# Gate and up products of a ternary feed-forward layer, two tiles at a time with seven block products for eight

## The edit

Three things change.

1. Gate and up work on two tiles at a time. The hidden row of 1024 and a chunk of 1024 output columns are split in 2x2 blocks, and seven block products stand for eight: 7 x 8 matmuls of 512 columns for a chunk of gate and up over two tiles. ScalarE copies three of the seven results out of PSUM, VectorE adds three more to the copies, SiLU and the product with up run by blocks of 512 columns, the latter mostly on GpSimd. The sums of the activations (`x_sums`) are made on VectorE.
2. The combined weight blocks for this (eight per chunk, 512 KB each with gate and up together) and for down are made by GpSimd during the second sequence's attention (`combine_blocks`, 38 calls there and ten in the first gate and up phase), where before only down's were made, at the start of the feed-forward layer. The blocks that don't stay in SBUF are streamed through seven slots of 512 KB, 18 for gate and up and 8 for down for every two tiles.
3. The residual rows `x2` go out to DRAM and come back before the output is formed. Normalizing and rounding the hidden rows move from VectorE to GpSimd, as do two of down's four sums. The order on TensorE is gate and up of pair p, then down of pair p - 1.

The diff, cut to its core:

```diff
-    w8_scr = dscr("w8_scr", [2, 128, 32768], FP8)
-    wd_scr = dscr("wd_scr", [7, 128, 4096], BF16)
+    gu_scr = dscr("gu_scr", [4, 8, 128, 2048], BF16)
+    wd_scr = dscr("wd_scr", [8, 128, 4096], BF16)
+    x2_scr = dscr("x2_scr", [NTILE, 128, E], F32)
...
+    def group(m):
+        q, x = divmod(m, 3)
+        return ("G", "U", "D")[x], q
+    def quantized_piece(c):
+        m, e = divmod(c, 2)
+        kind, q = group(m)
+        if kind == "D":
+            return 2, 2 * q + e
+        return (0, 1)[kind == "U"], 4 * (2 * (q % 4) + e) + q // 4
+    combined_at, stored_at = {}, {}
+    for m in range(48):
+        kind, q = group(m)
+        x = 8 + 20 * (2 * m + 1) // 3
+        if kind != "D" or q < NDC:
+            combined_at[x + 6] = m
+        stored_at[x + (11 if kind != "D" or q < NDC else 6)] = m
+    def combine_blocks(engine, own, b11, b12, b21, b22, t1, t2, t3, t4,
+                       done):
+        own.count(engine.tensor_tensor(t1, b12, b11, ALU.subtract,
+                                       saturate=False))
+        own.count(engine.tensor_tensor(t3, b22, b12, ALU.subtract,
+                                       saturate=False))
+        own.settle(engine)
+        own.count(engine.tensor_tensor(t2, b22, t1, ALU.subtract,
+                                       saturate=False))
+        own.settle(engine)
+        engine.tensor_tensor(t4, b21, t2, ALU.subtract,
+                             saturate=False).then_inc(done, 1)
...
+                    if s == 1 and x in combined_at:
+                        m = combined_at[x]
+                        gpsimd.wait_ge(t_q, 2 * m + 2)
+                        combine_blocks(
+                            gpsimd, gown,
+                            *(w8[m % 3][:, 512 * b:512 * (b + 1)]
+                              for b in (0, 1, 2, 3, 4, 5, 6, 7)), t_T)
+                        combined += 1
...
+    phases = [("GU", 0)]
+    for p in range(1, NP2):
+        phases += [("GU", p), ("D", p - 1)]
+    phases += [("D", LAST)]
+    ring = []
+    for kind, p in phases:
+        if kind == "GU":
+            ring += [("GU", p, n, i) for n in range(1, 4)
+                     for i in range(1, 7)]
+        else:
+            ring += [("D", p, i, h) for i in range(2, 6) for h in range(2)]
+    ring_index = {unit: m for m, unit in enumerate(ring)}
+    resident0 = {0: 0, 2: 1, 3: 2, 4: 3, 5: 4, 6: 5, 7: 6}
...
+            def reload(p, e):
+                need(sync, f_out[e], 16 * p)
+                sync.wait_ge(f_spill[e], 16 * (p + 1))
+                sync.dma_start(out=osb[:, E * e:E * (e + 1)],
+                               in_=x2_scr[2 * p + e]).then_inc(
+                                   f_back[e], 16)
...
-            def gate_up(t):
-                if t % 2 == 1 and t + 1 < NTILE:
-                    project(t + 1)
-                tensor.wait_ge(f_xqT[t % 2], 16 * (t // 2 + 1))
-                for Q in range(4):
-                    u = 4 * t + Q
-                    for x, ps, wsb, free, done in (
-                            (0, psG, w8g, f_gate, f_g_ps),
-                            (1, psU, w8u, f_gup, f_u_ps)):
-                        if t == 0:
-                            tensor.wait_ge(f_w_in[2 * Q + x], 16)
-                        need(tensor, free, u)
-                        for k in range(8):
-                            for n in range(2):
-                                a = INNER * k + 1024 * Q + 512 * n
+            def gate_up(p):
+                for n in range(4):
+                    u = 4 * p + n
+                    for i, (name, y, first, blk_) in enumerate(products7):
+                        unit = ("GU", p, n, i)
+                        if p == 0:
+                            if n == 0 and i in (0, 1, 2, 3, 6):
+                                tensor.wait_ge(
+                                    f_w_in[(0, 1, 2, 2, 1, 2, 1)[i]], 16)
+                            if n > 0 and i == 0:
+                                tensor.wait_ge(f_chunk_in, 32)
+                        if unit in ring_index:
+                            m = ring_index[unit]
+                            tensor.wait_ge(r_in[m % NRING],
+                                           16 * (m // NRING + 1))
+                        if n == 0 and i == 0:
+                            tensor.wait_ge(f_xqT[0], 16 * (p + 1))
+                        if n == 0 and i == 2:
+                            tensor.wait_ge(x_sum, p + 1)
+                        weights = gu_weights(p, n, i)
+                        for w in range(2):
+                            if i == 0:
+                                need(tensor, w_add[w], 3 * u)
+                            elif i == 1:
+                                need(tensor, (f_silu, f_last)[w],
+                                     (4, 1)[w] * u)
+                            elif i == 2:
+                                tensor.wait_ge(w_copy[w], 3 * u + 1)
+                            elif i == 3:
+                                tensor.wait_ge(w_add[w], 3 * u + 1)
+                            elif i == 4:
+                                tensor.wait_ge(w_copy[w], 3 * u + 2)
+                            elif i == 5:
+                                tensor.wait_ge(w_copy[w], 3 * u + 3)
+                            else:
+                                tensor.wait_ge(w_add[w], 3 * u + 2)
+                            for j in range(4):
+                                a = 2048 * w + 512 * j
                                 mm = tensor.matmul(
-                                    out=ps[:, 512 * n:512 * (n + 1)],
-                                    lhsT=xqT[t % 2][:, 128 * k:
-                                                    128 * k + 128],
-                                    rhs=wsb[:, a:a + 512],
-                                    start=(k == 0), stop=(k == 7))
-                        mm.then_inc(done, 1)
-                    if Q == 0 and t % 2 == 0:
-                        project(t + 1)
+                                    out=bank_gu(w, (y + n) % 2),
+                                    lhsT=x_block(name, j),
+                                    rhs=weights[:, a:a + 512],
+                                    start=(first and j == 0), stop=(j == 3),
+                                    skip_group_check=not first)
+                            mm.then_inc(w_ps[w], 1)
+                    if n < 2 and p < LAST:
+                        project(2 * p + 2 + n)
...
+            def load_unit(m):
+                if m >= len(ring):
+                    return
+                kind, p, n, i = ring[m]
+                if kind == "GU":
+                    src = gu_scr[n, products7[i][3]]
+                else:
+                    if p == 0 and n == 2 and i == 0:
+                        for b in range(2):
+                            scalar.wait_ge(c_out[b], 16 * 5)
+                    src = wd_scr[products7[n][3], :, 2048 * i:2048 * (i + 1)]
+                a = 4096 * (m % NRING)
                 scalar.dma_start(
-                    out=wring[:, 8192 * pos:8192 * (pos + 1)].bitcast(BF16),
-                    in_=wd_scr[b]).then_inc(r_in[n % 3], 16)
-            def rounding(t):
-                scalar.wait_ge(f_scale, t + 1)
-                for Q in range(4):
-                    q4 = slice(1024 * Q, 1024 * (Q + 1))
-                    scalar.activation(
-                        out=gup[:, q4], in_=gup[:, q4], func=AF.Identity,
-                        scale=mx[:, 7:8],
-                        bias=posmagic[:, 0:1]).then_inc(f_up, 1)
-            def down(p):
+                    out=wring[:, a:a + 4096].bitcast(BF16),
+                    in_=src).then_inc(r_in[m % NRING], 16)
...
+            def gate_up(p):
+                for n in range(4):
+                    u = 4 * p + n
+                    for i in range(7):
+                        copied = {0: 0, 2: 1, 3: 2}.get(i)
+                        if copied is not None:
+                            for w in range(2):
+                                scalar.wait_ge(w_ps[w], 7 * u + i + 1)
+                                if w == 0:
+                                    need(scalar, f_silu, 4 * u)
+                                elif u > 0:
+                                    scalar.wait_ge(
+                                        f_prod,
+                                        3 * u - 3 + (1, 3, 2)[copied])
+                                if n == 0 and p >= 2:
+                                    scalar.wait_ge(f_o, 2 * (p - 1))
+                                copy(cps[w][copied],
+                                     bank_gu(w, (n + (i == 3)) % 2),
+                                     w_copy[w])
+                        if i == 6:
+                            silu(p, n, 3)
+                        unit = ("GU", p, n, i)
+                        if unit in ring_index:
+                            scalar.wait_ge(w_ps[0], 7 * u + i + 1)
```

(171 more changed lines are left out.)

859 lines of the change are left out of this document (487 added, 372 removed).

## The computation

```python
def _weight_quant(w):                 # -1, 0, 1 times one scale
    scale = 1.0 / jnp.clip(jnp.mean(jnp.abs(w)), 1e-05)
    return jnp.clip(jnp.round(w * scale), -1.0, 1.0) / scale
def _act_quant(x):                    # whole numbers up to 127 times a row's scale
    scale = 127.0 / jnp.clip(jnp.max(jnp.abs(x), axis=-1, keepdims=True), 1e-05)
    return jnp.clip(jnp.round(x * scale), -128.0, 127.0) / scale
def _bitlinear(x, w):
    return jnp.einsum('bsi,oi->bso', _act_quant(x), _weight_quant(w))

x = x + attention(layernorm(x))       # 16 heads, causal, then Wo
h = layernorm(x)
gate = silu(_bitlinear(h, w_gate))    # 1024 -> 4096
up = _bitlinear(h, w_up)              # 1024 -> 4096
x = x + _bitlinear(gate * up, w_down) # 4096 -> 1024
```

## Baseline

| | |
|---|---|
| time, median of 3 runs | 2700.73 us (2695.88 to 2703.68) |
| profiled execution: time | 2702.91 us |
| profiled execution: span of the slowest core | 2701.4 us (the cores: 2685.2 to 2701.4) |
| PE busy | 2497.1 us, 92% |
| DVE busy | 1822.0 us, 67% |
| ACT busy | 1411.8 us, 52% |
| POOL busy | 643.0 us, 24% |
| chain that ended last, share by engine | PE 50%; DVE 1% |
| PE gate and up matmuls, L1476 | 468.0 + 464.9 us busy, x4096 |
| PE down matmuls with transposed products, L1517 | 284.1 us busy, x1280 |
| DMA | 383.94 MB, mean 142 GB/s |

### Its profile

How to read it: one execution, slowest core, us unless ns; L and a number is a source line. 1 busy time by engine, 2 the same in 40 slices (tenths; PEclk the granted TensorE clock), 3 DMA queues, 4 the chain that set the end, 5 groups by cost and what they waited for, 6 DMA issues and landing times.

```text
span 2701.4 us, 56625 instructions; the slowest of 8 cores (2685.2 to 2701.4 us)
## 1 busy us (share of the span) xinstructions
PE 2497.1 (92%) x16322; PEld 1255.4 (46%) x16322; DVE 1822.0 (67%) x3298; ACT 1411.8 (52%) x2203; POOL 643.0 (24%) x1076
## 2 busy tenths in 40 slices
PE   3899899898999999997989999999999999999996
PEld 1355555554455555554434444444444444444442
DVE  4798898885488888885776555655556555665553
ACT  1588888897488888886323223322223223323231
POOL 3444444440466666651220000000000000000000
PEclk9899999999899999998989999999999999999998
DMA  9566465567155555558443555346444455345543
GB/s 243 133 161 173 133 171 158 137 148 141 58 153 142 144 142 143 127 154 221 136 141 104 153 156 154 97 110 168 146 131 107 136 156 156 106 106 164 152 125 101
DMA packets 416645, 383.94 MB, mean 142 GB/s; under 512 B 313696, under 2 KB 361952, under 8 KB 403424
## 3 DMA queue, kind: packets, MB, share of 16 engines
q1 hardware_dynamic: 402816, 281.75, 41.9%
q10 hardware_dynamic: 13536, 98.57, 11.0%
HBM read 274.34 MB, written 47.19 MB: 119 GB/s over the span
## 4 chain that ended last, share of the span: by engine, by line
PE 50%; DVE 1%; issue 0%; SPq 0%; DMA 0%; ACT 0%; DVEq 0%; ACTq 0%
PE S L1476 32%; PE S L1517 14%; PE S L1454 4%; SPq L1435 0%; DVE gup L1615 0%; ACT gup L1545 0%; DVE h L702 0%; DVE mx L1618 0%; DMA even<-a_scr 0%; DVE gupq L1646 0%; DMA gqT<-gupq 0%; DVE fmv L706 0%; DVE asum L1363 0%; DVE asum L1360 0%; DVE wring L1365 0%
## 5 line engine op out<-in xcount | busy, mean ns | idle before, releaser
L1048 DVE TENSOR_REDUCE nmx<-S 128x1 f32<-128x512 f32 (+3 forms) x1280 | 725.7, 604 | 85.9 <-PE S L925 34.5
L1163 ACT ACTIVATE PT<-S 128x512 bf16<-128x512 f32 (+1 forms) x1152 | 605.3, 576 | 116.4 <-PE S L945 67.0
L1476 PE MATMUL S<-w8u,even 128*128 128x512 fp8e4 x2048 | 468.0, 382 | 9.7 <-DVE gup L1615 9.7
L1476 PE MATMUL S<-w8g,even 128*128 128x512 fp8e4 x2048 | 464.9, 380 | 6.7 <-PEq L802 6.6
L1575 ACT ACTIVATE gates<-S,fg 128x1024 f32<-128x1024 f32 x128 | 142.3, 1112 | 561.8 <-PE S L1476 561.4
L221 PE MATMUL S<-w8g,w8u 128*128 128x512 bf16 x1024 | 347.0, 381 | 1.5 <-DVE h L236 1.2
L984 PEld LDWEIGHTS S<-V,PT 128*128 128x128 bf16 x4352 | 251.5, 98 | 182.6 <-issue 48.1
L1615 DVE TENSOR_TENSOR gup<-S,gates 128x1024 f32<-128x1024 f32 x128 | 156.6, 1223 | 262.8 <-PE S L1476 254.8
L984 PE MATMUL S<-V,PT 128*128 128x65 bf16 x4352 | 299.0, 194 | 24.5 <-DVE oS L1078 23.0
L1476 PEld LDWEIGHTS S<-w8u,even 128*128 128x128 bf16 x2048 | 201.5, 98 | 255.7 <-issue 17.4
L1476 PEld LDWEIGHTS S<-w8g,even 128*128 128x128 bf16 x2048 | 200.7, 98 | 250.1 <-issue 10.4
(11 more groups left out here) (144 smaller groups left out, 3038.1 us busy)
## 6 DMA issues: line engine op xcount, KB each, us to landing
wring<-wd_scr ACTq DMA_DIRECT2D x94, 1024.0 KB, 6.8
wr<-wgT SPq DMA_DIRECT2D x64, 512.0 KB, 6.1
wr<-wuT SPq DMA_DIRECT2D x64, 512.0 KB, 5.3
wr<-wdT SPq DMA_DIRECT2D x64, 512.0 KB, 5.9
w8u<-wqp SPq DMA_DIRECT2D x16, 1024.0 KB, 8.8
out<-osb SPq DMA_DIRECT2D x32, 512.0 KB, 3.4
xb<-x SPq DMA_DIRECT2D x16, 512.0 KB, 6.0
a_scr<-oS SPq DMA_DIRECT2D x128, 64.0 KB, 3.0
```

The source lines that it names most:

```text
L1048: vector.tensor_reduce(out=nmx[U % 2][:, a:a + 1], in_=bank(n % 3, w), axis=AX.X, op=ALU.max, negate=True).then_inc(m_max, 1)
L1163: scalar.activation(out=PT[:, a:a + w], in_=slot(r, 0, w), func=AF.Exp).then_inc(slot_free, 1)
L1476: mm = tensor.matmul(out=ps[:, 512 * n:512 * (n + 1)], lhsT=xqT[t % 2][:, 128 * k: 128 * k + 128], rhs=wsb[:, a:a + 512], start=(k == 0), ...
```

## On the chip

Slower: a run takes 2.7% more time than it did.

The changed kernel takes 2780.51 us (median of 4 runs, 2757.4 us the lowest) against 2702.06 us before. One of the four runs, 3008.25 us, fell in the chip's slower state and is left out of the ratio. The ratio is 1.0266, with a 95% interval of 1.0177 to 1.0355: slower, where faster had been forecast. The profiled execution's slowest core has a span of 2755.9 us.

The account below looks back on a forecast made before the run. TensorE was taken to bound the feed-forward layer. The terms summed as 2701 - 110 + 20 + 15 + 22 - 17 = 2631 us, and 2638 with something for DMA waits; range 2592 to 2705 us.

Parts of the forecast that it names:

- The step that failed: Second attention: 38 combining calls of about 4.3 us, 163 us, put GpSimd over 90% busy; 20 us counted as cost.
- The way to a slower time that had been named: 512 KB loads landing in 6.7 us, TensorE waiting 6 us every pair, attention 50 us later: about 2735 us; slower 0.15.
- The other terms: Feed-forward layer and tail: 110 us saved, 17 gained at tail and start; 15 lost in first pair, 22 in gaps.
- The saving of TensorE's work: Feed-forward layer: 256 gate and up matmuls become 224, over 16 pairs 512 fewer, 110 us.
- The start: Feed-forward layer's start: first pair without a down product costs about 15 us once; smaller loads gain about 5 us.
- The gaps between block products: Feed-forward layer: sums, copies and adds leave TensorE small gaps, 1.5 us a pair, 22 us.
- The tail: End of the kernel: the last tile's tail, PE busy 1.88 of 20 us, now mostly covered, 12 us gained.
- The DMA load: Feed-forward layer: weights per pair 6.3 to 13.6 MB plus 2 MB residual rows, 69 of some 80 us, below full.

## Review

### Why the prediction was wrong: one cost on GpSimd was five times too small

**The main cause.** The change makes GpSimd combine weight blocks 38 times during the second sequence's attention, four operations of 1.1 us each time, and this holds the attention up. It ends 121 us later than before by the median of the cores (1268.4 to 1389.8 us). With these calls cut to almost nothing it ended at 1279.7 us and the kernel took 2665.56 us, faster than the 2700.78 us before. With the calls alone added to the kernel before, it ended at 1380.2 us and the kernel took 2828.7 us. The saving in the feed-forward layer was real, 67 us by the same median (58 on the slowest cores), and the loss outweighed it.

**The step that failed.** The prediction had the calls' duration right (4.3 us each, 163 us in all, as an estimate from a row of twice the width; they took 4.4) and reckoned that GpSimd would be over nine tenths busy, and then put 20 us on it without a row that gives this number. The attention paid about 110. GpSimd did not even get that full: it was busy for 360 of 480 us, 75%, because the attention stretched instead. The way to a slower time that had been named allowed for a GpSimd that holds the attention back by 50 us, less than half of what came, and put the rest on DMA. The other terms, from the end of the attention on, were to gain 90 us together (110 and 17, less 15 and 22) and gained 58 on the slowest cores, a smaller miss. With the calls cut the kernel was at 2665.56 us, 27 above the forecast of 2638 and inside its range.

**How 4.4 us on an engine with idle time become a wait of TensorE.** The queue of each engine runs in order. GpSimd rounds a piece, ScalarE takes its sign three steps later, and ScalarE's exponentials for TensorE stand behind that sign. The change put the combining right ahead of the next rounding. GpSimd's queue, ScalarE's and TensorE's around one such place, in the changed kernel (start, us, instruction, and the idle time before it):

```profile
1019.64 1.10 POOL L689 TENSOR_TENSOR w8o<-w8o 128x512 fp8e4<-128x512 fp8e4 x1 [0.20 <-POOL even L252]
1020.69 1.09 POOL L691 TENSOR_TENSOR w8o<-w8o 128x512 fp8e4<-128x512 fp8e4 x1
1021.93 1.09 POOL L694 TENSOR_TENSOR w8o<-w8o 128x512 fp8e4<-128x512 fp8e4 x1
1023.17 1.09 POOL L697 TENSOR_TENSOR w8o<-w8o 128x512 fp8e4<-128x512 fp8e4 x1
1024.24 1.12 POOL L1382 TENSOR_SCALAR wr<-wr,sw 128x1024 f32<-128x1024 f32 x1
```

```profile
1025.51 1.15 ACT L1298 ACTIVATE w8o<-wr,negmagic 128x1024 fp8e4<-128x1024 f32 x1 [4.39 <-POOL wr L1382]
1026.56 2.04 ACT L1256 ACTIVATE PT<-S 128x512 bf16<-128x512 f32 x4
```

```profile
1027.29 0.59 PE L1038 MATMUL S<-QT,KT 128*128 128x512 bf16 x1 [4.40 <-ACT PT L1256]
1027.67 0.63 PE L222 MATMUL S<-w8g,w8u 128*128 128x512 bf16 x1
```

The four combining operations ran from 1019.64 to 1024.26 us, and the rounding behind them ended at 1025.4 us. ScalarE stood still for 4.39 us for it, with four exponentials behind the sign, and TensorE for 4.40 us for the first of these. From 720 to 1260 us these waits came to 98.2 us (14.5 before), and TensorE's waits for the exponentials to 89.5 us (24.8 before).

**The order counts, and probably the load too.** With sign and combining some steps later, the attention ended at 1338.1 us, 52 earlier, and the kernel took 2714.24 us; TensorE's wait then moved to the softmax maxima, whose parts GpSimd makes too. With the four operations of a call also set two steps apart, it ended at 1315.8 us and the kernel took 2704.73 us, a ratio of 0.9994 (0.9954 to 1.0034) to before. The Trainium skill says of ScalarE and VectorE that, where they aren't saturated but cause bubbles on other engines, breaking up instructions may let work be done sooner (Perfetto Trace Analysis, Optimizing Scalar/DVE Operations). Here it was GpSimd, and a run of four instructions that was broken up; it gave 22 us. What then remained was 47 us against before. Of these 11 stay without any combining. The rest is probably load, which is argued and not shown: GpSimd was busy for 402.64 of 480 us, and only about 10 of the 77 idle us went to waits for other engines or for loads.

**Why this ends at the time of before.** With the operations set apart, the 67 us of the feed-forward layer should outweigh the 47 us lost, and on the median core they did: it was typically at 2677.4 us, against 2691.7 us before. But the slowest core was 20 us above that median, against 9 us before. In the profiled execution TensorE waited 7.7 to 10.2 us for a single unit of down's weights on three cores; that these waits make up the lag of the slowest core wasn't shown run by run.

**The granted clock followed and added to it.** From 720 to 1200 us it was 0.99 before, with TensorE busy for 443.0 us, and 0.92 in the changed kernel, with TensorE busy for 380.2 us; with the calls left out it was 0.99 again, with 439.5 us. After the idle stretch of 4.40 us shown above it was 0.50 (1027 to 1029 us), the level of 1.2 GHz, and one matmul of 512 columns took 0.63 us, where 0.38 us is the usual time in this stage. The size of this part can be read from the slowest cores: up to the end of the attention TensorE was busy for 1109.1 us before and 1132.3 us after, with nearly the same work (9938 and 9954 weight loads), and idle for 162.5 and 252.0 us. So about 23 of the 113 us are longer busy time, which goes with the lower clock, and 90 are idle time.

**The saving of TensorE's work was right.** Seven block products for eight take away 512 matmuls of 512 columns, 110 us at 0.215 us each. From the end of attention TensorE was busy for 1388.0 us before and 1286.9 us after, 101 less. The other 9 us fit with the lower clock at the start (0.86 from 1384 to 1550 us, where it was 0.94 from 1271 to 1450 us before), which wasn't tried by itself. Its idle time there grew from 42 to 85 us; that is how 101 became 58:

- The start, put at 10 us net in the prediction (15 for a first pair without a down product, less 5 for smaller loads), cost 29: 49 us idle up to 1550 us, where 20 were idle before up to 1450. With the ten combining calls of this phase cut to almost nothing, 26 us were idle there on the slowest core, 23 less. The prediction didn't price these calls.
- The gaps between block products were put at 22 us and were 13 from 1550 to 2680 us. Of the 13, 10 were waits for VectorE's adds.
- The tail was to gain 12 us and gained nothing: 23 us idle, 22 before. With gate and up of the last pair done, the last eight transposes still went one by one through the DMA queue, and GpSimd's two sums of 4.05 us stood behind them, where VectorE takes 1.22 us for one. In the chain of waits at the end of the changed kernel:

```profile
2697.16 13.44 SPq L1562
...
2720.95 2.82 DMA gup<-gupq
...
2723.97 4.05 POOL gup L1893
2728.06 0.07 issue
2728.13 4.08 POOLq L1524
```

The Trainium skill gives GpSimd 4497 ns and VectorE 2293 ns for a sum of two f32 operands of 2048 columns, 1.96 times as long (GPSIMD Engine Reference, Performance versus the Vector engine). No run here has this sum on f32. On f16 GpSimd took 4.05 us and VectorE 1.22 us, so that the move cost a factor of 3.3 here.

**The DMA load was a little higher than worked out, and below full as forecast.** 69 of some 80 us had been worked out, a share of 0.86; from 1600 to 2600 us the mean share was 0.89 to 0.97 by core at 261 to 264 GB/s, and TensorE was busy for 987 to 999 of 1000 us. A wait of 6 us in every pair, the slower way that had been named, did not come, though a unit of down's weights took 9.4 us to land where 6.7 had been feared. But there is little room. TensorE waited 12 to 15 us for a single load on one or two of the eight cores in three of the variants: with the second attention's combining left out, with the first phase's ten calls left out, and with sign and combining later. Each time the slowest core was among them.

### What to carry to other kernels

An engine with two fifths of its time free isn't free to lend: before work is put there, look at what stands behind it in its queue and in the queues of those that wait for it, and price one call by the length of the hold-up it causes, not by the share of idle time it fills. If the work has to go there, issue it in single operations with others' work between, and let the consumers run some steps later; that took 74 of 121 us away here, by two edits of the order alone (and of the store behind it). And when a change both saves on the limiting engine and moves set-up work to another stage, run the moved work by itself in the old kernel first: here that one run shows +128 us, and it needs no line of the new products.

### What the runs showed of the hardware that had not been expected

The same instruction on GpSimd depends strongly on the operation. From 1600 to 2600 us of the changed kernel, in this order: subtract and multiply, subtract alone with f16 out, multiply and add:

```profile
L767 POOL TENSOR_SCALAR even<-even,fmv 128x1024 f32<-128x1024 f32 x26 | 98.3, 3782 | 47.4 <-DVE fmv L760 47.4
...
L804 POOL TENSOR_SCALAR even<-even 128x1024 f16<-128x1024 f32 x25 | 69.3, 2773 | 5.5 <-POOL even L799 5.5
...
L799 POOL TENSOR_SCALAR even<-even,fmv 128x1024 f32<-128x1024 f32 x25 | 28.1, 1122 | 0.0
```

Subtract and multiply with two per-row scalars take 3782 ns, where multiply and add with one take 1122 ns. The attention's own normalization on GpSimd, which adds a negated mean and multiplies, takes 1194 ns on the same width with two per-row scalars (bf16 out). VectorE takes 802 ns for the subtracting form and 694 ns for the f16 one. Whether it is the subtraction wasn't tried by itself. From 1600 to 2600 us it cost this kernel little, since TensorE was 99% busy there. In the start of the layer, where TensorE was idle for 49 us, it wasn't tried.
